# A small memset on POOL behind every row gather and every scatter of the edge stage

**Trace summary.** One profiled execution on the slowest core, in us unless ns is written; L12 is line 12 of the kernel. 1 busy time (PEld: TensorE's weight loads), 2 busy tenths in 40 slices (PEclk: granted clock), 3 DMA queues, 4 the chain that ended last, 5 costly groups with the idle time before them and its releaser, 6 DMA issues. The chain is left out here.

```text
span 5621.3 us, 60648 instructions
## 1 busy us (share of the span) xinstructions
PE 2972.9 (53%) x16592; PEld 2114.5 (38%) x16592; DVE 2994.8 (53%) x4301; ACT 1454.2 (26%) x5679; POOL 2939.3 (52%) x3274
## 2 busy tenths in 40 slices
PE   2788888887899999754446058133332123332000
PEld 0345445544788888643334035122221012221000
DVE  5787888874699999559996024011111001111177
ACT  0234333343688888200000012000000000000000
POOL 1000000000566667447777757777777777777665
PEclk9778888886899999555555555555555555555555
DMA  6656665664566666341111023111111111111144
GB/s 153 83 89 96 95 91 94 95 96 77 92 100 103 103 101 100 93 126 12 12 12 20 6 62 90 17 37 37 37 37 32 14 36 37 35 35 32 22 166 138
DMA packets 583689, 381.06 MB, mean 68 GB/s; under 512 B 404995, under 2 KB 524851, under 8 KB 577747
## 3 DMA queue, kind: packets, MB, share of 16 engines
q1 hardware_dynamic: 384376, 216.58, 17.2%
q10 hardware_dynamic: 89403, 109.89, 11.3%
q0 software_dynamic: 109728, 52.69, 7.9%
HBM read 232.80 MB, written 145.29 MB: 67 GB/s over the span
## 5 line engine op out<-in xcount | busy, mean ns | idle before, releaser
L1569 POOL DMA_INDIRECT e_row<-scratch_table,e_edge x2048 | 1984.9, 969 | 704.1 <-issue 670.7
L1750 PE MATMUL f_psY<-f_w,f_hid 128*128 128x64 f32 x1568 | 347.3, 423 | 1591.3 <-ACT f_hid L1701 1591.3
L1750 PEld LDWEIGHTS f_psY<-f_w,f_hid 128*128 128x128 f32 x1568 | 338.1, 332 | 1666.1 <-ACT f_hid L1701 1540.5
L964 POOL MEMSET a_wproj<- 128x128 f32 x1 | 0.2, 211 | 1377.0 <-POOLq L161 1377.0
L1650 DVE TENSOR_TENSOR e_e<-e_row,e_b 128x512 f32<-128x512 f32 x16 | 11.2, 697 | 1330.8 <-DMA e_row<-scratch_table,e_edge 1330.6
L1608 DVE TENSOR_TENSOR i_hot<-f_psH,i_digit 128x1024 bf16<-128x1024 f32 x512 | 579.3, 1210 | 7.4 <-ACT f_psH L1689 7.4
L1077 ACT ACTIVATE prob<-psS,low 128x100 f32<-128x100 f32 x1568 | 514.1, 373 | 62.1 <-DVE low L1110 62.1
L472 PE MATMUL psH<-h,c_w 128*128 128x448 f32 x1008 | 514.1, 598 | 3.7 <-ACT h L584 1.9
L808 DVE SCALAR_TENSOR_TENSOR acc<-psE,acc 128x896 f32<-128x896 f32 x392 | 424.6, 1083 | 46.7 <-PE psE L489 39.3
L1733 PE MATMUL f_psH<-i_hot 128*128 128x128 bf16 x2048 | 264.7, 310 | 322.7 <-DVE i_hot L1608 322.7
L1709 ACT ACTIVATE e_weight<-e_drop 128x1024 f32<-128x1024 f32 x16 | 16.9, 1056 | 1603.9 <-DVE e_drop L1663 1603.9
(11 more groups left out here) (281 smaller groups left out, 5551.8 us busy)
## 6 DMA issues: line engine op xcount, KB each, us to landing
stack<-scratch_parts ACTq DMA_DIRECT2D x504, 112.0 KB
e_row<-scratch_table,e_edge POOLq DMA_INDIRECT x2048
scratch_y<-f_y ACTq DMA_DIRECT2D x49, 512.0 KB
scratch_state<-e_state SPq DMA_DIRECT2D x16, 1536.0 KB, 6.0
g_y<-scratch_y SPq DMA_DIRECT2D x24, 1024.0 KB, 8.0
val<-scratch_vpad SPq DMA_DIRECT2D x672, 35.0 KB
scratch_parts<-h2p ACTq DMA_DIRECT2D x56, 336.0 KB, 4.0
keys<-scratch_kpad SPq DMA_DIRECT2D x112, 155.0 KB
```

The lines of the kernel that those rows point to most:

```text
L1569: pool.indirect_dma_start(out=row[s][:, f, :], out_offset=None, in_=table_dram, in_offset=bass.IndirectOffsetOnAxis(ap=edge[s][:, 0, f:f + ...
L1750: m = pe.matmul(psY[par][:, j, e * C:(e + 1) * C], hid[e][:, j * 128:(j + 1) * 128], w2[:, e, :], start=True, stop=True)
```

**Old kernel.**

| | before |
|---|---|
| time, median of 3 runs | 5617.4 us |
| profiled execution, time | 5622.85 us |
| profiled execution, span | 5621.3 us |
| edge stage, about | 2455 to 5317 us of the span |
| POOL busy in the whole span | 2939.3 us (52%), 3274 instructions |
| DVE busy | 2994.8 us (53%) |
| PE busy | 2972.9 us (53%) |
| ACT busy | 1454.2 us (26%) |
| DMA engines in the edge stage, busy share | 0.08 to 0.27 |
| granted TensorE clock in the edge stage | 0.50 of full |

**Task.**

```python
h = (x_flat @ W_gat).reshape(M, HEADS, NUM_EXPERTS)
src = jnp.concatenate([edge_index[0], loops])
dst = jnp.concatenate([edge_index[1], loops])
a_src = (h * att_src).sum(-1)
a_dst = (h * att_dst).sum(-1)
e = jax.nn.leaky_relu(a_src[src] + a_dst[dst], negative_slope=0.2)
e_max = jax.ops.segment_max(e, dst, num_segments=M)
ee = jnp.exp(e - e_max[dst])
denom = jax.ops.segment_sum(ee, dst, num_segments=M)
alpha = ee / (denom[dst] + 1e-16)
msg = h[src] * alpha[:, :, None]
agg = jax.ops.segment_sum(msg, dst, num_segments=M).reshape(M, HEADS * NUM_EXPERTS) + b_gat
scores = _layernorm(agg, ln_gamma, ln_beta).reshape(M, HEADS, NUM_EXPERTS).mean(1)
...
for ei in range(NUM_EXPERTS):
    g = jnp.where(topk_i == ei, w, 0.0).sum(-1)
    hh = jax.nn.gelu(x @ W1[ei] + b1[ei], approximate=False)
    out = out + g[..., None] * (hh @ W2[ei] + b2[ei])
```

**Patch.** A helper `Pace` owns a scratch tile of 128 partitions x 8 x 128 floats. After each gather and each of the 128 scatters POOL writes zeros to one of the 8 slices of the tile; the last write of eight raises a semaphore, and before the first write of the next eight POOL waits for it. Nothing reads the tile. No other instruction changes.

```diff
+class Pace:
+
+    EVERY, COLS = 8, 128
+
+    def __init__(self, nc, ctx, lasting, name):
+        self.idle = ctx.enter_context(nc.sbuf_tensor(f"{name}_idle", [128, self.EVERY, self.COLS], F32))
+        self.passed = lasting.enter_context(nc.semaphore(f"{name}_passed"))
+        self.rested = lasting.enter_context(nc.semaphore(f"{name}_rested"))
+
+    def rest(self, pool, at, group):
+
+        if at == 0 and not (isinstance(group, int) and group == 0):
+            pool.wait_ge(self.rested, group)
+            pool.sem_inc(self.passed, 1)
+        m = pool.memset(self.idle[:, at, :], 0.0)
+        if at == self.EVERY - 1:
+            m.then_inc(self.rested, 1)
...
             def _(pool):
+                pace = Pace(nc, ctx, ctx, "e")
                 pool.memset(zeros[:], 0.0).then_inc(zeroed, 1)
 
-                def gather(turn, s):
+                def gather(turn, s, scattered):
...
                         pool.indirect_dma_start(out=row[s][:, f, :], out_offset=None, in_=table_dram,
                                                 in_offset=bass.IndirectOffsetOnAxis(ap=edge[s][:, 0, f:f + 1].bitcast(I32), axis=0)
                                                 ).then_inc(rows_in[s], 16)
+                        pace.rest(pool, f % Pace.EVERY, (turn * AHEAD + s) * (FC // Pace.EVERY) + (f + scattered) // Pace.EVERY)
 
                 for s in range(AHEAD):
-                    gather(0, s)
+                    gather(0, s, 0)
...
                     pool.indirect_dma_start(out=b_dram, out_offset=bass.IndirectOffsetOnAxis(ap=posi[:, 1, t:t + 1], axis=0),
                                             in_=node_dst[:, t, :], in_offset=None,
                                             bounds_check=EDGES - 1, oob_is_err=False).then_inc(b_placed, 16)
+                    pace.rest(pool, t % Pace.EVERY, (AHEAD * FC + t) // Pace.EVERY)
...
                     for s in range(AHEAD):
-                        gather(turn, s)
+                        gather(turn, s, 128)
```

**After the run.** New time over old: 1.0304, so slower.

The changed kernel takes 5785.7 us (median of 8 runs, 5779.67 to 5794.6); the kernel before, run beside it, takes 5613.86 us (median of 8). It is slower by the ratio 1.0304, 95% interval 1.0292 to 1.0317, or 172 us between the medians. The profiled executions took 5622.85 us before and 5791.57 us after, with spans of 5621.3 and 5790.0 us: 168.7 us apart.

What follows compares the result with a forecast made beforehand. POOL was taken to bound the edge stage, with all 2176 memsets on its path: 5617 us plus 381 us (0.175 us each) gave 5998 us. Likeliest time 6000 us, range 5660 to 6180 us; slower 0.85.

Steps and rivals of the forecast that it cites:

- POOL bounds the stage from the first gather on, with no slack ahead of the scatters, and all added work lies on the path: Edge stage: POOL sets the pace; node placing on DVE ends at 3046.9 us, before the first scatter at 3111.85 us.
- The semaphore wait at every eighth memset is met before it is reached and costs nothing: On POOL, at every eighth memset: the wait is met long before; no time was added for it.
- How long the memset lasts: On POOL: a 128x128 memset lasts 0.21 us, taken from the only earlier memset of this shape.
- Each memset moves the next gather back by 0.15 to 0.21 us, "if the 0.30 us of issue stays as it is": Behind POOL's gathers and scatters: 2176 memsets add 326 to 457 us, taken as 0.175 us each, 381 us in sum.
- The condition: Between POOL's gathers: the 0.30 us of issue in each 1.25 us period stays unchanged when a memset is added.
- The term: Delay of the next gather on POOL per memset: 0.175 us, 381 us over 2176 memsets.
- The 0.30 us of issue is preparation of the next gather that can run under a memset: Between POOL's gathers: 0.21 us fits into 0.30 us, time about 5620 us or slightly less; within 0.2% 0.08, faster 0.07.
- The opposite case: Between POOL's gathers: each memset brings an issue gap of its own, time past 6200 us; no separate chance given.

**Why the prediction was wrong: the direction held, the cost of a memset was taken too large.**

The main cause of the measured outcome: POOL issues its 2176 indirect DMAs one behind another and sets the pace of the whole edge stage, and each memset lengthens the gap from the end of one to the start of the next from 0.305 to 0.384 us. That is 0.079 us x 2176 = 172 us, and 172 us were measured. The memset itself lasts 0.222 us; 0.143 us of it are paid out of the 0.305 us that POOL stood idle between two such DMAs anyway.

- **POOL bounds the stage from the first gather on, with no slack ahead of the scatters, and all added work lies on the path: right.** (The 128 scatters stand behind the first 512 gathers and not, as the prediction has it, behind all 2048; the sum is the same.) With memsets behind the first 512 gathers alone the kernel was 43 us slower (ratio 1.0078, 1.0061 to 1.0094), which is 512 times 0.084 us (0.079 us of gap and 0.007 us of a longer gather would make 44 us). The cost is there even in the stretch where DVE is busy counting edges.
- **The semaphore wait at every eighth memset is met before it is reached and costs nothing: right.** Ahead of all 2176 memsets POOL stood idle for 1.5 us in sum. With one-column memsets and the same waits the kernel took 5605.28 us beside 5606.02 us for the kernel before.
- **How long the memset lasts: right.** 0.21 us forecast from the only memset of that shape, 0.222 us measured over 2176.
- **Each memset moves the next gather back by 0.15 to 0.21 us, "if the 0.30 us of issue stays as it is": the step that failed.** The condition doesn't hold. The term was set at 0.175 us and the gap grew by 0.079 us, and so the sum came to 172 us instead of 381 us. Behind a memset POOL stands idle only 0.16 to 0.17 us. The gap is the larger of two: 0.305 us, or the memset and 0.163 us. The 0.163 us is taken from the runs with 128 and 256 columns (0.384 - 0.222 and 0.491 - 0.328 us). The beat and the gather in this table are means over 60 beats in a row, from about 2653 us on; the gap is the one less the other:

| columns | memset, mean us | beat, us | gather, us | gap, us | max(0.305, memset + 0.163) | us more by the gap x 2176 | us more measured |
|---|---|---|---|---|---|---|---|
| no memset | | 1.250 | 0.945 | 0.305 | | | |
| 1 | 0.118 | 1.248 | 0.943 | 0.305 | 0.305 | 0 | -0.7 |
| 24 | 0.138 | 1.258 | 0.953 | 0.305 | 0.305 | 0 | 15.5 |
| 128 | 0.222 | 1.337 | 0.953 | 0.384 | 0.385 | 172 | 172 |
| 256 | 0.328 | 1.442 | 0.951 | 0.491 | 0.491 | 405 | 409 |

- **"The 0.30 us of issue is preparation of the next gather that can run under a memset": named as the way to the other side, and half true.** Some 0.14 us of the gap can be filled by a memset. But the prediction asked whether 0.21 us fit into 0.30 us, and what had to fit is 0.21 us into 0.142 us, since 0.163 us still follow the memset. A gap that can be filled is not one that can be filled whole. The opposite case, in which each memset brings an issue gap of its own on top, did not occur: the gap is 0.384 us with the memset in it.
- **What wasn't in the sum.** A typical gather gets longer: in one execution, those beside a 128-column memset lasted 951 ns and those without one 944 ns. Over 2048 gathers that is 14 us, about the 15.5 us that memsets of 24 columns cost, where the gap stayed at 0.305 us and a gather lasted 953 ns (that the longer gathers are all of this cost is not shown, since the kernel before was not profiled on that chip). With 128 columns it is not seen in the sum, since in the profiled execution the gathers' busy time came to 1984.9 us as before: about 14 us less of it was drawn-out gathers in the loop. Why gathers get longer, and whether the memsets have to do with the fewer drawn-out ones, stays open.

The evidence of the page before could have warned. The 448 plain-address DMAs on POOL that load the attention values have next to no issue time ahead of them (16 us in all), while two indirect ones in a row never have less than 0.30 us between them. The rows of the memset, of the next memset and of a plain DMA with no gap, on which the 0.15 to 0.21 us rest, hold no indirect DMA at all: they show what a memset costs beside instructions without that gap. And the trace speaks against the gap being time in which the instruction queue still prepares the next one. It shows the queue's own step for the scatters (POOLq) beside the scatters themselves:

```profile
L1581 POOLq MOVE  x128: 29/29/29, 3098.9 to 3267.3; - x128
L1581 POOL DMA_INDIRECT scratch_b<-e_node_dst,i_posi x128: 982/985/1033, 3111.8 to 3278.3; - x128
```

These are one line's instructions: durations in ns (min/median/max), then the first and last start. The queue is 11 to 13 us ahead of the engine, some nine scatters. So the 0.30 us seem to arise behind the queue, where one indirect DMA hands over to the next. That is also seen where a gather is drawn out; the gap is counted from its end and not from the beat (before, POOL):

```profile
3434.72 3.36 POOL L1569 DMA_INDIRECT e_row<-scratch_table,e_edge  x1 [0.30 <-issue]
3438.39 0.94 POOL L1569 DMA_INDIRECT e_row<-scratch_table,e_edge  x1 [0.30 <-issue]
```

What the 0.30 us consist of stays open. The Trainium skill, page "Perfetto Trace Analysis", section "DMA Instruction — SWDGE (GPSIMD)", places the profiler's end of such a DMA where the last DSP (one of POOL's processors) has written its descriptors, with the end of the instruction on the DSP after that. By that, a part of the gap could be the tail of the gather before. The traces show neither this nor its opposite: a memset's record starts directly behind a gather, and 0.163 us of the gap are left behind the memset. No run here separates such a tail from a start-up of the next gather.

**What to carry to other kernels.**

Before pricing a small instruction put between two others on a bounding engine, look at the gap that is there already: the price is not its duration, but what the new gap exceeds the old one by. Here the gap between two indirect DMAs on POOL doesn't grow for a memset of up to 0.14 us (0.138 us, 24 columns, was the longest tried that left it alone), and beyond that the memset is paid in full, times 2176. The kernel's time was unchanged only with one column; with 24 columns it was 15.5 us longer, most likely because the gathers themselves got longer. Take the price from rows with the same neighbours, since a memset between plain instructions shows nothing of how an indirect DMA behaves behind one; and where an engine's work is a chain of over 2000 equal steps, take beat, work and gap over some tens of steps, because a timeline row with two decimals is too coarse for a cost that is paid 2176 times.

**What the runs showed of the hardware that had not been expected.**

- Between two indirect DMAs on POOL lie 0.305 us, from the end of one to the start of the next, also behind a drawn-out one; only once in every 128 gathers it is 3.1 to 3.4 us instead. With a memset of 1 or 24 columns between them the gap is the same 0.305 us; with 128 columns it is 0.384 us and with 256 columns 0.491 us. The memset's record starts at once, and 0.16 to 0.17 us of idle time follow it, or 0.19 us behind one of 0.118 us.
- The recorded length of a memset over 128 partitions on POOL: 0.118 us for 1 column, 0.138 us for 24, 0.222 us for 128, 0.328 us for 256, all of float32. From these, the fixed part is about 0.118 us and a column costs 0.82 ns. The beats agree: 1.442 - 1.337 = 0.105 us for 128 columns more.
- Semaphore waits that are already met cost nothing measurable between indirect DMAs: 271 of them, with one-column memsets, left the time at ratio 0.9996 (0.9987 to 1.0006).
- A gather beside memsets of 24 columns or more lasts 0.951 to 0.953 us where it lasted 0.945 us; beside memsets of one column (0.943 us) no such lengthening is seen.
